# Stage 4 of a four-layer kernel: scale and shift of two layer norms, applied per partition in ScalarE's copy of the turned norm instead of in a second VectorE pass

## The chip, the cores and the metric

The kernel runs on one core of one Trainium2 chip. The metric is the device time of one execution in microseconds; lower is better. The time before is the median of three runs.

## The reference

x has 4 batches of 1024 tokens with 256 features. Four layers follow one another, each `x = layernorm(x + layer(x))`: an attention block, a gated feed-forward block, a selective-scan block (`L1_attn`), and a mixture of eight experts. The change touches the scan block alone. What is computed there, per batch:

```
nx = layernorm(x) * ln1_g + ln1_b
x_proj, gate = split(nx @ in_W + in_b)
mixed = conv1d(x_proj, width 3, per feature) + dw_b
dt = softplus(mixed @ dt_W + dt_b); bt, ct = tanh(mixed @ b_W + b_b), tanh(mixed @ c_W + c_b)
state = exp(dt * a) * state + dt * bt * mixed          # over the 1024 tokens
y = (ct * state + d_skip * mixed) * sigmoid(gate)
x2 = x + y @ out_W + out_b
h = layernorm(x2) * ln2_g + ln2_b
x3 = x2 + gelu(h @ f1_W + f1_b) @ f2_W + f2_b
```

The gains and shifts ln1_g, ln1_b, ln2_g, ln2_b have one value for each of the 256 features.

## The kernel before, in words

The program has five stages, divided by meeting points of all engines. Each engine has its own written-out order of work, and semaphores with running counts tie the engines together (`now(per, n, k)` is the k-th count of batch n where a batch makes `per` of them; `before` the same for the batch ahead of it). Stages 1 and 2 are the attention, stage 3 the rest of the first layer and the feed-forward, stage 4 the scan block (from about 1475 to 1970 us in the profile), stage 5 the experts.

In stage 4 a batch of 1024 tokens is worked on at a time, as 8 tiles of 128 tokens by 256 features. It passes through three norms:

- The *first norm* (`first_dve`, line 1516) of the batch's input. TensorE turns it (`flip8(0, norm_a, ...)` in `first_pe`, line 2056), so that features lie on partitions and tokens in the free dimension. ScalarE copies the turned norm from PSUM to `T_a` (`first_act`, line 1068, the copy at line 1071), and the projections with in_W read `T_a`.
- The *second norm* (`second_dve_1`, line 1569) of x2. It is turned in the same way (`second_pe`, line 2094), copied to `T_b` (`turned_act`, line 1117, the copy at line 1119), and read by the projection with f1_W (`up_pe`).
- The *last norm* (`second_dve_2`, line 1575), which has no gain and shift. It is the block's output and, turned and copied once more by `turned_act`, the input of the router's logits.

The first two are made by the helper `scaled_normal` (line 1389): statistics of the 8 tiles (line 1392), mean and variance (1396), variance plus epsilon (1398), then **pass one**, (x - mean) * gain for each tile (1402), then a wait for POOL's power (variance to the -1/2), then **pass two**, times that, plus shift (1407). Gain and shift are 128 x 256 tiles, since features lie in the free dimension; they come by broadcasting loads. The last norm is made by `normal` (line 1411): the same statistics (1414, 1418, 1420), then the wait for POOL's power, then one pass, (x - mean) * power (1425). Stage 3 has norms of both sorts, on 4 tiles, with POOL's power at line 704 and its additions at lines 710 and 712.

The order of one step of stage 4, which overlaps the second half of batch b with the first half of batch b + 1 (`step4_dve` and its like on the other engines):

- VectorE: second norm of b; the first half of the expert choice of b - 1 (`top_first`); convolution of b + 1 (1527, 1529); `top_second` of b - 1; the elementwise parts of the scan of b + 1 (1537, 1541, 1543); first norm of b + 2 where there is one; the scan (1551) and gating (1558, 1560) of b + 1; the addition (1580) and the last norm of b; the addition for x2 of b + 1 (1567).
- TensorE: first turn and in_W projections of b + 1; the expert count of b - 1; the second turn of b; the projections for the scan of b + 1 (`scan_pe_1`, `scan_pe_2`, by the helper's line 2052); f1_W and f2_W of b (2052, 2113); out_W of b + 1 (2090); the last turn and the logits of b.
- ScalarE: `first_act` of b + 1; the copy of the second turn of b; the activations for the scan of b + 1; gelu of b (1125); the decay of b + 1 (1102); the copy of the last turn of b.
- POOL: in `second_pool_1` (line 787) the power for the second norm of b (helper line 762) and straight after it two additions of 128 x 2048 elements, which prepare the residual (792, 794); the products for the scan of b + 1 (773, 778); the power for the first norm of b + 2; sending the rows of b - 1 to the experts' buffers by indirect DMA, eight for each of the two choices (757), in front of and behind the product with the state (785); the power for the last norm.

A prologue does the first norms of batches 0 and 1 and the scan half of batch 0. The last step has no scan beside it.

The small weights of stage 4 are loaded by SP's queue at the start of stage 3 (lines 579 to 591), ahead of the clearing of the experts' row buffer (594) and of the loop that loads the third and later chunks of stage 3; `W5_IN` is the count that their semaphore reaches.

## Time and profile before

| | |
|---|---|
| median of 3 runs | 2253.52 us (2252.44 to 2256.57) |
| profiled execution | 2254.64 us, span 2252.9 us |
| mean granted clock of TensorE | 0.917 of full |
| busy share: TensorE, VectorE, ScalarE, POOL | 81%, 64%, 49%, 14% |
| stage 4 | about 1475 to 1970 us of the span |

The profile is of one execution. Its rows give the start of a group of instructions from the span's start, the time it took, the engine, the line of the kernel, the operation with the shapes of output and input, and how many there were; in brackets stands the idle time before it and what ended that. DVE is VectorE, ACT ScalarE, PE TensorE, PEld its weight load, SPq the queue of SP.

### The profile page before, as it was taken

What the parts mean: (1) busy time and instruction counts of PE and PEld (TensorE: products, weight loads), DVE (VectorE), ACT (ScalarE), POOL (GpSimd) and SP (SyncE); (2) the same over time, 40 slices, a digit from 0 to 9 for tenths busy, and PEclk for the clock granted to TensorE, in tenths of its full rate; (3) what the DMA queues carried; (4) which work ended last, traced back from release to release, by engine and by line L of the source; (5) the groups of instructions that cost most, each with busy time, mean ns of one, the idle gap of its engine ahead of it and who ended that gap; (6) DMA issues with size and microseconds to landing.
All of it is one profiled execution on the core that took longest, in us unless ns stands there. A gap on an engine that the chain in (4) does not pass through costs nothing.

```text
span 2252.9 us, 29524 instructions
## 1 busy us (share of the span) xinstructions
PE 1829.6 (81%) x8694; PEld 1067.5 (47%) x8787; DVE 1447.1 (64%) x2605; ACT 1112.7 (49%) x1612; POOL 314.7 (14%) x224
## 2 busy tenths in 40 slices
PE   7965799999999999996699999963888785639883
PEld 5641355555555554554455655532463535425552
DVE  4875688888888888883466776445585646311113
ACT  3545799999999999994111111121414140111113
POOL 0000000000000000000111121002332635322222
PEclk9986999999999999998799999976989897759997
DMA  4652211211112111113501011000010201033345
GB/s 129 174 144 91 96 64 59 64 63 63 62 63 66 61 63 62 59 47 86 168 10 47 9 52 32 10 28 0 19 38 19 76 17 54 6 113 94 95 99 163
DMA packets 183548, 149.99 MB, mean 67 GB/s; under 512 B 88327, under 2 KB 155263, under 8 KB 183492
## 3 DMA queue, kind: packets, MB, share of 16 engines
q1 hardware_dynamic: 175140, 140.67, 20.4%
q0 software_dynamic: 7680, 8.56, 2.0%
q8 instruction: 27, 0.44, 0.1%
q14 instruction: 29, 0.24, 0.0%
q10 hardware_dynamic: 672, 0.07, 0.0%
HBM read 94.96 MB, written 54.44 MB: 66 GB/s over the span
## 4 chain that ended last, share of the span: by engine, by line
PE 39%; issue 22%; DVE 18%; ACT 9%; POOL 5%; SPq 4%; DMA 1%; DVEq 1%; POOLq 0%; ACTq 0%
PE banks L1877 8%; PE banks L2192 5%; PE banks L1822 5%; PE banks L2052 4%; DVE arena L1337 4%; PE banks L1835 4%; ACT arena L953 3%; PE banks L1857 3%; DVE arena L1353 3%; PE banks L2198 2%; DVE arena L1402 2%; POOL x_by_expert L757 2%; ACT arena L932 1%; PE banks L1846 1%; PE banks L1759 1%
## 5 line engine op out<-in xcount | busy, mean ns | idle before, releaser
L1337 DVE SCALAR_TENSOR_TENSOR arena<-arena,banks 128x1024 f32<-128x1024 f32 x256 | 310.2, 1219 | 70.5 <-ACT arena L953 59.9
L1353 DVE CUSTOM_DVE_ANT_0 arena<-arena,banks 128x1024 f32<-128x1024 f32 x256 | 306.7, 1219 | 24.0 <-PE banks L1877 8.5
L967 ACT ACTIVATE arena<-arena 128x1024 f32<-128x1024 f32 x256 | 291.9, 1144 | 21.2 <-DVE arena L1353 19.5
L953 ACT ACTIVATE arena<-banks 128x1024 f32<-128x1024 f32 x256 | 261.6, 1028 | 50.9 <-PE banks L1857 37.5
L1822 PEld LDWEIGHTS banks<-arena 128*128 128x128 f32 x2048 | 231.7, 141 | 91.1 <-issue 64.3
L1822 PE MATMUL banks<-arena 128*128 128x128 f32 x2048 | 270.9, 275 | 3.5 <-ACT arena L932 1.3
L1877 PE MATMUL banks<-arena 128*128 128x512 bf16 x977 | 248.7, 383 | 27.6 <-DVE arena L1353 12.5
L2052 PE MATMUL banks<-arena 128*128 128x512 f32 x448 | 208.1, 625 | 28.3 <-DVE arena L1626 10.1
L932 ACT ACTIVATE arena<-banks 128x512 f32<-128x512 f32 x336 | 191.5, 599 | 12.5 <-PE banks L1822 12.5
L1857 PE MATMUL banks<-arena 128*128 128x512 bf16 x466 | 150.7, 399 | 49.5 <-DVE arena L1337 23.6
L1985 PE MATMUL banks<-arena 128*128 128x512 f32 x384 | 172.6, 600 | 3.4 <-ACT arena L1025 3.4
L1877 PEld LDWEIGHTS banks<-arena 128*128 128x128 bf16 x1024 | 85.0, 99 | 171.1 <-DVE arena L1353 78.6
L2052 PEld LDWEIGHTS banks<-arena 128*128 128x128 f32 x448 | 88.5, 200 | 143.8 <-issue 110.5
L1304 DVE COPY arena<-banks 128x512 f32<-128x512 f32 x176 | 118.2, 686 | 42.3 <-PE banks L1822 42.3
L1835 PE MATMUL banks<-arena 128*32 128x512 f32 x1024 | 137.0, 608 | 1.3 <-ACT arena L939 1.3
L691 POOL MEMSET arena<- 128x128 f32 x1 | 0.2, 205 | 878.2 <-SPq L410 878.2
L2192 PE MATMUL banks<-arena 128*128 128x512 f32 x256 | 114.3, 605 | 8.9 <-ACT arena L1165 8.9
L1985 PEld LDWEIGHTS banks<-arena 128*128 128x128 f32 x384 | 71.8, 192 | 90.4 <-issue 82.0
L1694 DVE TENSOR_TENSOR arena<-banks,arena 128x512 f32<-128x512 f32 x32 | 22.2, 692 | 139.8 <-ACT arena L1170 139.8
L1032 ACT ACTIVATE arena<-banks 128x512 f32<-128x512 f32 x48 | 28.7, 597 | 153.9 <-PE banks L1985 153.9
L1857 PEld LDWEIGHTS banks<-arena 128*128 128x128 bf16 x512 | 38.6, 103 | 125.5 <-DVE arena L1337 100.1
L1119 ACT ACTIVATE arena<-banks 128x2048 f32<-128x2048 f32 x8 | 15.0, 1878 | 155.4 <-PE banks L2046 155.4
(224 smaller groups left out, 2647.2 us busy)
## 6 DMA issues: line engine op xcount, KB each, us to landing
arena<-in_L_attn_x SPq DMA_DIRECT2D x16, 512.0 KB, 5.1
arena<-q_planes SPq DMA_DIRECT2D x64, 128.0 KB
arena<-k_planes SPq DMA_DIRECT2D x64, 128.0 KB
q_planes<-arena SPq DMA_DIRECT2D x16, 384.0 KB, 2.9
k_planes<-arena SPq DMA_DIRECT2D x16, 384.0 KB, 4.4
arena<-q_planes SPq DMA_DIRECT2D x32, 192.0 KB
arena<-k_planes SPq DMA_DIRECT2D x32, 192.0 KB
arena<-fq_planes SPq DMA_DIRECT2D x96, 48.0 KB
```

The source lines that it names most:

```text
L932: act.activation(pT[k // 4 % 2][:, 4 * h:4 * h + 4, (k % 4) * P:(k % 4 + 1) * P], bank(4 + h).rearrange("p (t n) -> p t n", t=4), ACT.Copy ...
L953: act.activation(sn[u % 2], bank(2 * (u % 2), 2), ACT.Sin, scale=SIN_SCALE).then_inc(sin_made, 1)
L967: act.activation(logits[:, u, :], logits[:, u, :], ACT.Exp, scale=-1.0, bias=nmax[:, u:u + 1], accum_out=rsum[:, u:u + 1]).then_inc(exp_ma ...
L1337: dve.scalar_tensor_tensor(out=logits[:, u, :], in0=sn[u % 2], scalar=10.0, in1=bank(2 * (u % 2), 2), op0=ALU.add, op1=ALU.mult).then_inc( ...
L1353: dve.tensor_tensor_reduce(out=logits[:, u, :], in0=logits[:, u, :], in1=bank(2 * (u % 2), 2), scale=1.0, scalar=3.0e38, op0=ALU.add, op1= ...
L1822: last = pe.transpose(bank(4 + part)[:, j * P:(j + 1) * P], logits[:, k, c:c + P], ident)
L1835: last = pe.matmul(bank(6)[HD * j:HD * (j + 1), :], v_pair[:, tt, HD * (q // 2):HD * (q // 2 + 1)], pT[q % 2][:, tt, :], start=(tt < 4), s ...
L1857: last = pe.matmul(bank(2 * (u % 2) + c), fq[hh][:, st * P:(st + 1) * P], fk[hh][:, c * 512:(c + 1) * 512], start=True, stop=True)
L1877: last = pe.matmul(bank(2 * (u % 2) + c), qs[hh][:, a, st * P:(st + 1) * P], ks[hh][:, a, c * 512:(c + 1) * 512], start=(a == 0), stop=(a ...
L1985: last = pe.matmul(bank(at + 2 * (m % 2)), w[:, k, m * P:(m + 1) * P], xpT[r][:, k, :], start=(k == 0), stop=(k == KD - 1))
L2052: last = pe.matmul(bank(at + c), w[:, k, m * P:(m + 1) * P], src[:, k, c * CH:(c + 1) * CH], start=(k == 0), stop=(k == KD - 1))
L2192: last = pe.matmul(bank(at + 2 * (m % 2)), w[:, k, m * P:(m + 1) * P], XT[:, k, :], start=(k == 0), stop=(k == KD - 1))
```

## The change

The gain and shift of the first two norms of stage 4 are no longer applied by VectorE. Both norms are made by `normal`, in one pass, and ScalarE's copy of the turned norm becomes two Identity activations, one for each half of the features, with the gain as its per-partition scale and the shift as its per-partition bias. The last turn's copy stays a plain Copy. The four broadcasting loads (128 KB each) become eight loads of a column of 128 values. VectorE makes one count less in each of the two norms, and all waits on `dve_f` and `dve_b` are renumbered (5 becomes 4, 11 becomes 10, and the positions behind the dropped one move down by one). What `scaled_normal` did ahead of its first pass (two waits that the output tile is free) `normal` does ahead of its only pass, behind the wait for POOL.

```diff
-W5_IN = 16 * (15 + 8 + 2 * 7)
+W5_IN = 16 * (11 + 8 + 2 * 11)
...
-        ln1g_b, ln1b_b, ln2g_b, ln2b_b, outb_b, f2b_b = (take(D) for _ in range(6))
+        outb_b, f2b_b = (take(D) for _ in range(2))
+        ln1g, ln1b, ln2g, ln2b = (take(KD) for _ in range(4))
...
-                             (ln1g_b, t["L1_attn_ln1_g"].partition_broadcast(P)), (ln1b_b, t["L1_attn_ln1_b"].partition_broadcast(P)),
-                             (ln2g_b, t["L1_attn_ln2_g"].partition_broadcast(P)), (ln2b_b, t["L1_attn_ln2_b"].partition_broadcast(P)),
...
-                for dst, src in ((tap_b, "dw_b"), (dt_b, "dt_b"), (b_b, "b_b"), (c_b, "c_b"), (a_neg, "a_log"), (skip, "d_skip")):
+                for dst, src in ((tap_b, "dw_b"), (dt_b, "dt_b"), (b_b, "b_b"), (c_b, "c_b"), (a_neg, "a_log"), (skip, "d_skip"),
+                                 (ln1g, "ln1_g"), (ln1b, "ln1_b"), (ln2g, "ln2_g"), (ln2b, "ln2_b")):
                     sp.dma_start(dst[:, k:k + 1], col(t["L1_attn_" + src], k)).then_inc(w5_in, 16)
...
-                pool.wait_ge(dve_b, before(11, n, 4))
+                pool.wait_ge(dve_b, before(10, n, 4))
...
-                pool.wait_ge(dve_b, now(11, n, 3))
+                pool.wait_ge(dve_b, now(10, n, 3))
                 power8(pool_b, var_b, rstd_b)
-                pool.wait_ge(dve_b, before(11, n, 10))
+                pool.wait_ge(dve_b, before(10, n, 9))
...
-                act.activation(flat2(T_a), bank(0, 4), ACT.Copy).then_inc(act_a, 1)
+                act.activation(T_a[:, 0], bank(0, 2), ACT.Identity, scale=ln1g[:, 0:1], bias=ln1b[:, 0:1])
+                act.activation(T_a[:, 1], bank(2, 2), ACT.Identity, scale=ln1g[:, 1:2], bias=ln1b[:, 1:2]).then_inc(act_a, 1)
...
-            def turned_act(i, r, k, m):
-                act.wait_ge(pe_b, now(8, 2 * i + r, k))
+            def scaled_act(i, r):
+                act.wait_ge(pe_b, now(8, 2 * i + r, 1))
+                act.activation(T_b[:, 0], bank(4, 2), ACT.Identity, scale=ln2g[:, 0:1], bias=ln2b[:, 0:1])
+                act.activation(T_b[:, 1], bank(6, 2), ACT.Identity, scale=ln2g[:, 1:2], bias=ln2b[:, 1:2]).then_inc(act_b, 1)
+
+            def turned_act(i, r):
+                act.wait_ge(pe_b, now(8, 2 * i + r, 7))
                 act.activation(flat2(T_b), bank(4, 4), ACT.Copy).then_inc(act_b, 1)
...
-                turned_act(i, r, 1, 1)
+                scaled_act(i, r)
...
-                turned_act(i, r, 7, 6)
+                turned_act(i, r)
...
-                then = step(dve_f, [now(5, n, 0)])
+                then = step(dve_f, [now(4, n, 0)])
                 dve.wait_ge(x5_in[r], 16 * (i + 1))
-                scaled_normal(then, xr[r], norm_a, ln1g_b, lambda j: ln1b_b, pool_f, now(1, n, 1), stats5, mom5, var5, rstd5, ST)
+                normal(then, xr[r], norm_a, pool_f, now(1, n, 1), stats5, mom5, var5, rstd5, ST)
...
-                then = step(dve_b, [now(11, n, 0)])
-                scaled_normal(then, x2, norm_b, ln2g_b, lambda j: ln2b_b, pool_b, now(4, n, 1), stats_b, mom_b, var_b, rstd_b, ST,
+                then = step(dve_b, [now(10, n, 0)])
+                normal(then, x2, norm_b, pool_b, now(4, n, 1), stats_b, mom_b, var_b, rstd_b, ST,
                        lambda: (dve.wait_ge(pe_b, before(8, n, 7)), dve.wait_ge(x3_out, 32 * (n + 1))))
```

## Rows read from the trace of the kernel before

**Rows 1.** The page: shares of the chain of work that ended last, by engine, whole span.
```profile
PE 39%; issue 22%; DVE 18%; ACT 9%; POOL 5%; SPq 4%; DMA 1%; DVEq 1%; POOLq 0%; ACTq 0%
```

**Rows 2.** Stage 4: busy us by engine PE, PEld, DVE, ACT, POOL; clock; DMA share; GB/s.
```profile
1475.00:1970.00 495.00, 350.79 (x1118) 213.28 (x1118) 279.64 (x553) 128.66 (x108) 170.49 (x98) 0.84 0.08 28
```

**Rows 3.** VectorE's timeline, second norm of batch 0 (start, us, work [idle before <-releaser]).
```profile
1579.05 0.17 DVE L1398 TENSOR_SCALAR arena<-arena 128x8 f32<-128x8 f32 x1
1579.26 11.11 DVE L1402 SCALAR_TENSOR_TENSOR arena<-arena 128x256 f32<-128x256 f32 x8
1590.40 3.26 DVE L1407 SCALAR_TENSOR_TENSOR arena<-arena 128x256 f32<-128x256 f32 x8
```

**Rows 4.** Chain of work that ended last, inside the same norm.
```profile
1581.29 9.09 DVE arena L1402 x3
```

**Rows 5.** Timeline of POOL beside the same norm.
```profile
1579.30 1.64 POOL L762 TENSOR_TENSOR arena<-arena 128x8 f32<-128x8 f32 x1 [20.61 <-DVE arena L1398]
1580.90 4.14 POOL L792 TENSOR_TENSOR arena<-arena 128x2048 f32<-128x2048 f32 x1
1585.12 4.58 POOL L794 TENSOR_TENSOR arena<-arena 128x2048 f32<-128x2048 f32 x1
```

**Rows 6.** Timeline of VectorE in stage 3, a norm of one pass.
```profile
1389.92 4.73 DVE L1425 TENSOR_SCALAR arena<-arena 128x256 f32<-128x256 f32 x4 [1.12 <-POOL arena L704]
```

**Rows 7.** Timeline of POOL beside it.
```profile
1389.85 1.99 POOL L710 TENSOR_TENSOR arena<-arena 128x1024 f32<-128x1024 f32 x1
1391.80 2.05 POOL L712 TENSOR_TENSOR arena<-arena 128x1024 f32<-128x1024 f32 x1
```

**Rows 8.** Timeline of VectorE, stage 4, last norm of batch 0.
```profile
1662.72 0.17 DVE L1420 TENSOR_SCALAR arena<-arena 128x8 f32<-128x8 f32 x1
1664.72 2.68 DVE L1425 TENSOR_SCALAR arena<-arena 128x256 f32<-128x256 f32 x8 [1.82 <-POOL arena L762]
```

**Rows 9.** Timeline of VectorE, first norms of batches 0, 1 and 2.
```profile
1479.44 0.17 DVE L1398 TENSOR_SCALAR arena<-arena 128x8 f32<-128x8 f32 x1
...
1482.94 3.26 DVE L1407 SCALAR_TENSOR_TENSOR arena<-arena 128x256 f32<-128x256 f32 x8
...
1542.81 0.17 DVE L1398 TENSOR_SCALAR arena<-arena 128x8 f32<-128x8 f32 x1
...
1549.64 4.62 DVE L1551 TENSOR_TENSOR_SCAN arena<-arena 128x1024 f32<-128x1024 f32 x2
...
1636.19 0.17 DVE L1398 TENSOR_SCALAR arena<-arena 128x8 f32<-128x8 f32 x1
...
1643.03 2.29 DVE L1551 TENSOR_TENSOR_SCAN arena<-arena 128x1024 f32<-128x1024 f32 x1
```

**Rows 10.** Timeline of ScalarE, stage 4.
```profile
1489.97 1.88 ACT L1071 ACTIVATE arena<-banks 128x2048 f32<-128x2048 f32 x1 [13.81 <-PE banks L2046]
...
1629.21 2.12 ACT L1125 ACTIVATE arena<-banks,arena 128x1024 f32<-128x1024 f32 x2
...
1639.97 2.19 ACT L1102 ACTIVATE arena<-arena 128x1024 f32<-128x1024 f32 x2
```

**Rows 11.** Timeline of TensorE, scan projections beside batches 0 and 1.
```profile
1600.71 27.73 PE L2052 MATMUL banks<-arena 128*128 128x512 f32 x64 [2.27 <-DVE arena L1529]
...
1705.10 29.33 PE L2052 MATMUL banks<-arena 128*128 128x512 f32 x64 [5.03 <-DVE arena L1626]
```

**Rows 12.** Timeline of POOL, rows sent out in the steps of batches 1 and 2.
```profile
1757.16 4.66 POOL L785 TENSOR_TENSOR arena<-arena 128x1024 f32<-128x1024 f32 x2
...
1845.61 0.97 POOL L757 DMA_INDIRECT x_by_expert<-arena  x1 [0.31 <-issue]
1846.89 2.96 POOL L757 DMA_INDIRECT x_by_expert<-arena  x1 [0.30 <-issue]
```

**Rows 13.** TensorE in one stretch: length, busy us (instructions), granted clock, DMA share, GB/s.
```profile
1492.00:1497.40 5.40, 5.40 (x9) 0.68 0.00 0
```

**Rows 14.** Queue of SP at the start of stage 3.
```profile
1078.34 0.43 SPq L591 DMA_DIRECT2D arena<-in_L_attn_dw_b  x1
```

More of the change, by code:

```diff
@@ L620, in keep @@
             def keep(i, r):
-                sp.wait_ge(dve_b, now(11, 2 * i + r, 10))
+                sp.wait_ge(dve_b, now(10, 2 * i + r, 9))
                 sp.dma_start(x_all[:, bass.ds(ST * (2 * i + r), ST), 0:D], norm_b).then_inc(x3_out, 16)
@@ L765, in first_pool @@
                 n = 2 * i + r
-                pool.wait_ge(dve_f, now(5, n, 3))
+                pool.wait_ge(dve_f, now(4, n, 3))
                 power8(pool_f, var5, rstd5)
@@ L796, in second_pool_2 @@
             def second_pool_2(i, r):
-                pool.wait_ge(dve_b, now(11, 2 * i + r, 9))
+                pool.wait_ge(dve_b, now(10, 2 * i + r, 8))
                 power8(pool_b, var_b, rstd_b)
@@ L1511, in _ @@
             dve.sem_inc(dve_a, 15)
-            dve.sem_inc(dve_f, 5)
-            dve.sem_inc(dve_b, 11)
+            dve.sem_inc(dve_f, 4)
+            dve.sem_inc(dve_b, 10)
             dve.wait_ge(w5_in, W5_IN)
@@ L1576, in second_dve_2 @@
                 n = 2 * i + r
-                then = step(dve_b, [now(11, n, 5)])
+                then = step(dve_b, [now(10, n, 4)])
                 dve.wait_ge(pe_b, now(8, n, 6))
@@ L1593, in top_first @@
                 over_e = lambda a: a[:, at].unsqueeze(2).to_broadcast([P, ST, E])
-                dve.wait_ge(dve_b, now(11, b, 11))
+                dve.wait_ge(dve_b, now(10, b, 10))
                 for best, s, mask, src in ((top1, s1, mask1, lg_all[:, at]), (top2, s2, mask2, rest6)):
@@ L2057, in first_pe @@
                 n = 2 * i + r
-                pe.wait_ge(dve_f, now(5, n, 5))
+                pe.wait_ge(dve_f, now(4, n, 4))
                 pe.wait_ge(dve_a, before(15, n, 15))
@@ L2095, in second_pe @@
                 n = 2 * i + r
-                pe.wait_ge(dve_b, now(11, n, 5))
-                pe.wait_ge(dve_b, before(11, n, 11))
+                pe.wait_ge(dve_b, now(10, n, 4))
+                pe.wait_ge(dve_b, before(10, n, 10))
                 flip8(4, norm_b, pe_b)
@@ L2118, in turn_pe @@
                 n = 2 * i + r
-                pe.wait_ge(dve_b, now(11, n, 10))
+                pe.wait_ge(dve_b, now(10, n, 9))
                 flip8(4, norm_b, pe_b)
```

## The prediction

> **What bounds the kernel now.** I read the page's chain first: no engine holds the end alone, TensorE has 39% of it, VectorE 18%, POOL 5%, and 22% is time in which an engine waits for nothing the profile shows [rows 1]. So the question is which engine carries the end in the stretch that the change touches. Stage 4 takes 495 us, and in it TensorE is busy for 351 us, VectorE for 280 us, ScalarE for 129 us [rows 2]: the end passes from engine to engine, and a shorter instruction counts only where it stands on that chain. The timelines then give it place by place.
>
> *The second norm of a batch is on the chain.* Its variance is ready at 1579.05 + 0.17 = 1579.22; pass L1402 starts at 1579.26 and takes 11.11 us, pass L1407 ends at 1590.40 + 3.26 = 1593.66 [rows 3]. So norm end minus variance is 14.44 us. The chain runs through it [rows 4]: three tiles of L1402 hold 9.09 us of the end. The reader should see why eight equal tiles need 11.11 us where the same pass needs 3.27 us elsewhere (1479.65 to 1482.94, [rows 9]): POOL runs the power for this norm from 1579.30 to 1580.94, then at once its two wide additions, 4.14 and 4.58 us, until 1589.70 [rows 5]. One VectorE tile sticks behind each. VectorE goes on with the convolution, and TensorE's scan projections wait for that for 2.27 us [rows 11]. The other three batches have the same pattern, 11.1 us each.
>
> *The first norm* of batch 0 is on the chain alone (nothing else has started), that of batch 1 stands ahead of the scan of batch 0, and that of batch 2 ahead of the scan of batch 1; see below.
>
> **The change part by part.** Eight norms lose one pass, four of each kind. In its place the one pass left needs POOL's power first, where the old first pass ran beside it. A one-pass norm with nothing beside it shows the new length: variance ready 1662.89, pass from 1664.72 to 1667.40 [rows 8], so 4.51 us.
> - *First norm, batch 0.* Before: 1479.61 to 1486.20 [rows 9], 6.59 us. After 4.51. Saved 2.1 us, all on the chain.
> - *First norm, batch 1.* Variance 1542.98, the scan of batch 0 starts 1549.64 [rows 9]: 6.66 against 4.51 plus a step of 0.03, saved 2.1 us; VectorE itself is what the scan waits for.
> - *First norm, batch 2.* Without the pass it would end at 1636.36 + 4.51 = 1640.87, but the scan also needs ScalarE's decay, ready at 1639.97 + 2.19 = 1642.16 [rows 10]. The scan moves from 1643.03 [rows 9] to about 1642.25: 0.8 us. What is late next is the decay.
> - *First norm, batch 3.* Here POOL has rows of batch 0 to send out, and its product with the state (1757.16, [rows 12]) comes after the scan is over: POOL is late, and it starts sending after the power, whose time doesn't change. Saved 0.
> - *Second norms.* The new pass starts just behind POOL's additions. The row nearest to this is in stage 3: there POOL's power is also followed by two additions, starting 1389.85, and the one-pass norm of four tiles starts 0.07 us after, at 1389.92, and takes 4.73 us [rows 6, 7], twice stuck, ending 0.80 us after the second addition (1393.85). Seven norms of stage 3 stand like that, the other six within 0.2 us of it. So here: two tiles stick until 1589.70, four more than in stage 3 follow at 2.68/8 = 0.335 us each: 1589.70 + 0.80 + 1.34 = 1591.84 against 1593.66. Saved 1.8 us, not the 3.3 us of a pass, and four times that is 7.3 us. Bounds: 0 if the room behind it is not there; 9.9 us if the pass goes before the additions (second rival). I take 1.8, the row of the same order of work.
> - *Is TensorE ready that much earlier?* Beside batch 0 it waits 2.27 us [rows 11], minus 0.24 us for the slower ScalarE copy ahead of it: 2.0 us of room for 1.8. Beside batch 1 it waits 5.03 us, batch 2 alike. ScalarE's padded copy (L1075), which the convolution reads, is there before the norm's new end in every step. Batch 3 has no scan beside it.
> - *ScalarE.* One activation of 2048 columns, 1.88 us, becomes two of 1024 with pointers; two such back to back took 2.12 us, and 2.19 us with a pointer as scale [rows 10]. Cost 0.24 us (bounds 0.24 and 0.31), eight times. On the chain it stands twice: behind the first norm of batch 0, and in the last step, where TensorE and ScalarE have only the second norm to do: 0.5 us. Elsewhere it lies beside the norm or ahead of a wait of ScalarE for TensorE; with batch 0's room gone it would cost 0.24 more. Identity (L1075, L1084) already runs in stage 4 beside the same functions without a table load of its own, so none is added.
> - *Queue of SP.* Four broadcast loads go, eight column loads come in stage 3. Each issue is 0.43 us [rows 14] and a short gap; four more make some 1.9 us more of issue ahead of the clearing of the row buffer and of the loads for the third chunk. Those loads are wanted tens of us later, and stage 4's wait is for a sum of small transfers long landed. I take 0; bounds 0 and 1.9 us.
> - *Waits.* The semaphore counts are renumbered; the test that the second norm's output is free now stands after POOL's power, and was satisfied by then already. VectorE's wait for the power keeps nothing waiting but its own pass. 0.
>
> *A rule weighed.* One of POOL's sends took 2.96 us, the one before it 0.97 us [rows 12]; VectorE ran a two-input instruction (L1541) beside the long one, so that kind disturbs a send already. The first norm of batch 3 lies beside the first of eight such sends, and POOL is late there. The removed pass was of the two-input kind, the new one has one input, and I take their disturbance as equal: 0. Bound: the new pass holds back POOL for its whole 2.68 us [rows 8], and the end by as much. The Trainium skill (SBUF — State Buffer, Who interferes with whom) says that a one-source instruction in the two-port mode keeps POOL from writing descriptors, and infers that a two-tensor one does not. By that rule the sum would lose the 2.7 us, 2244.4 us; by the trace 2241.7. On the second half row and page differ, and the row decides.
>
> **Sum.** 2.1 + 2.1 + 0.8 + 0 + 7.3 - 0.5 = 11.8 us. The profiled execution took 2254.64 us (span 2252.9), 1.1 us above the median 2253.52; from it 2242.8, from the median 2241.7. I give 2241.7. A measurement of this kernel can tell about 0.2%, 4.5 us, from no change.
>
> **The rivals.**
> - *The second norms' gain is hidden.* If TensorE is still busy with the next batch's projections, or ScalarE late, when the convolution ends, only 5.0 minus 0.3 = 4.7 us of the first norms is left: 2248.8 us. For it: only 0.2 us of room in batch 0. Against it: 5.03 us beside batch 1 [rows 11]. Losing batch 0 alone gives 2243.5. Chance of the whole: 0.05.
> - *VectorE wins the race.* The power's end releases both VectorE and POOL's own addition. If the pass gets in first, it ends 4.51 us after the variance, not 14.44: 9.9 us a batch, capped by TensorE's waits at 2.0 and 5.0 and 5.0, so 2.0 + 5.0 + 5.0 + 9.7 + 5.0 - 0.3 = 26.4 us: 2227.1. Against it: POOL was first in all seven cases of stage 3, by 0.07 us [rows 6, 7]. Chance 0.06. The same section of the Trainium skill says that the one to issue first keeps the port for its whole instruction. By that rule, the race decides all of this case's 26 us, and the trace agrees with it in stage 3.
> - *Slower: TensorE's clock.* Nine matmuls took 5.40 us at a mean granted clock of 0.68, 600 ns each [rows 13]; at the full clock 64 took 27.73 us, 433 ns each [rows 11]. That is nearly in proportion, so at the lower of the two levels, 1.2 GHz, a scan projection stretch of 64 would cost some 27.7 us more (estimate). If a shifted pause lets the clock be low through one such stretch, the result is about 2269; it decides from 43% of one stretch, 11.8 of 27.7. Against it: the pauses ahead of these stretches get shorter, not longer. The same rows speak a little for the other way: beside batch 1 the stretch takes 29.33 us, 1.6 more than beside batch 0, behind the longer pause of 5.03 us; with a shorter pause up to 3.2 us may come back in two steps. Chance of slower 0.03.
> - *POOL's sends are held up* by the new pass in the first norm of batch 3, as bounded above: 2244.4 us, the same sign, inside the range. For it: a send stretched to 2.96 us. Against it: the pass it replaces was longer and disturbed too. Chance 0.10.
> - *The change doesn't do what it says:* a second norm's pass that is gone but waits as long as before gives no change, 2253.5 us. Stage 3's rows exclude it but for some stray effect. Chance 0.02.
>
> **How the numbers follow.** Forecast 0.74, sends held up 0.10, hidden 0.05, race 0.06, clock 0.03, nothing 0.02. The range reaches up to 2246.0 (sends 2.7 us later, batch 0's 1.8 lost) and down to 2237.5 (3.2 us of clock given back and 1 us of noise). The race's 2227 and the slower case stay outside. Faster: 0.74 + 0.10 + 0.06 and 0.03 of the hidden case, which lies at the border of 0.2%, 0.93; same: 0.02 of it and the 0.02 of no effect, 0.04; slower: 0.03.
>
> **What would show it.** The second norms: no L1407 pass, one pass of eight tiles of some 10.9 us, with two tiles of over 4 us; its end 12.6 us after the variance. The first norm of batch 0: 4.5 us. ScalarE: pairs of about 2.1 us. TensorE's pause beside batch 0 shrinks to about 0.2 us, beside batch 1 to about 3.4 us. POOL's additions as long as before. I am wrong if a pass of 2.7 us stands ahead of the additions, if TensorE goes from batch 0's projections to the scan's without a pause and late, or if stages 3 or 5 change by over 1 us.

## The result, and the profile after

The changed kernel takes 2242.32 us (median of 5 runs, 2240.78 to 2243.91) against 2254.66 us before (median of 5, 2252.44 to 2256.57). The ratio is 0.9947, 95% interval 0.9935 to 0.9959: 12 us, or half a per cent, faster. A second set of 5 runs of the same file gave 2242.49 us, ratio 0.9949 (0.9936 to 0.9963). The profiled execution has a span of 2240.6 us, 12.3 less than before.

The page's chain by engine, after:

```profile
PE 40%; issue 24%; DVE 16%; ACT 9%; POOL 5%; SPq 4%; DMA 1%; DVEq 1%; POOLq 0%; ACTq 0%
```

VectorE's share went from 18% to 16% [rows 1]; TensorE's is 40%. The places that the change touches answer to [rows 3 to 12] as follows. VectorE's timeline, the first norms of batches 0, 1 and 2 (the pass of the first, and the scans that follow the other two):

```profile
1482.32 2.67 DVE L1431 TENSOR_SCALAR arena<-arena 128x256 f32<-128x256 f32 x8 [1.90 <-POOL arena L762]
...
1546.44 4.62 DVE L1557 TENSOR_TENSOR_SCAN arena<-arena 128x1024 f32<-128x1024 f32 x2
...
1637.28 4.62 DVE L1557 TENSOR_TENSOR_SCAN arena<-arena 128x1024 f32<-128x1024 f32 x2 [1.39 <-ACT arena L1103]
```

Each pass is one of 2.67 us. The scan of batch 0 starts straight behind the norm of batch 1, as before; the scan of batch 1 now waits 1.39 us for ScalarE's decay; before, the decay was ready ahead of VectorE [rows 9, 10].

VectorE and POOL beside the second norm of batch 0:

```profile
1578.05 10.36 DVE L1431 TENSOR_SCALAR arena<-arena 128x256 f32<-128x256 f32 x8 [1.81 <-POOL arena L762]
1588.44 0.81 DVE L1533 TENSOR_SCALAR arena<-arena 128x1024 f32<-128x1024 f32 x1
```

```profile
1576.32 1.64 POOL L762 TENSOR_TENSOR arena<-arena 128x8 f32<-128x8 f32 x1 [20.83 <-DVE arena L1426]
1577.91 3.81 POOL L792 TENSOR_TENSOR arena<-arena 128x2048 f32<-128x2048 f32 x1
1581.81 4.51 POOL L794 TENSOR_TENSOR arena<-arena 128x2048 f32<-128x2048 f32 x1
```

The pass of eight tiles takes 10.36 us, not the 2.67 of the same pass above: POOL's two additions lie beside it. They are shorter than before, 3.81 and 4.51 us against 4.14 and 4.58 [rows 5]; before, a two-input tile was under way when the first one started, and that this is the reason was not tested. The norm ends 12.17 us after its variance (1576.24), not 14.44.

TensorE's scan projections beside batches 0, 1 and 2:

```profile
1595.83 27.63 PE L2058 MATMUL banks<-arena 128*128 128x512 f32 x64
...
1697.45 29.43 PE L2058 MATMUL banks<-arena 128*128 128x512 f32 x64 [2.31 <-DVE arena L1632]
...
1808.91 30.65 PE L2058 MATMUL banks<-arena 128*128 128x512 f32 x64 [3.42 <-DVE arena L1632]
```

Beside batch 0 TensorE now goes on without a pause (the row has no idle time): it is ready only then. The pauses beside batches 1 and 2 shrank from 5.03 us [rows 11] to 2.31 and 3.42 us, and are still there. The 64 projections behind them did not get shorter: 29.43 and 30.65 us, where before they took 29.33 us [rows 11] and, beside batch 2, 29.43 us:

```profile
1817.54 29.43 PE L2052 MATMUL banks<-arena 128*128 128x512 f32 x64 [5.03 <-DVE arena L1626]
```

The length goes with the granted clock: it is 1.00 in the stretches of 27.63 and 27.73 us, 0.94 in those of 29.33 and 29.43, and 0.90 in that of 30.65.

ScalarE's pair, and POOL's sends in the step of batch 1:

```profile
1488.76 1.21 ACT L1071 ACTIVATE arena<-banks,arena 128x1024 f32<-128x1024 f32 x1 [11.80 <-PE banks L2052]
1489.87 1.20 ACT L1072 ACTIVATE arena<-banks,arena 128x1024 f32<-128x1024 f32 x1
```

```profile
1736.92 1.20 POOL L757 DMA_INDIRECT x_by_expert<-arena  x1 [0.20 <-issue]
1738.43 0.98 POOL L757 DMA_INDIRECT x_by_expert<-arena  x1 [0.30 <-issue]
...
1743.56 2.11 POOL L757 DMA_INDIRECT x_by_expert<-arena  x1 [0.30 <-issue]
...
1749.29 4.67 POOL L785 TENSOR_TENSOR arena<-arena 128x1024 f32<-128x1024 f32 x2
```

A scaled activation takes 1.20 us where one with a bias alone takes 1.11 [rows 10]. The sends beside the new one-input pass (1736.83 to 1739.53 on VectorE) took 1.20 and 0.98 us, where the three beside the two old passes had taken 1.29, 1.19 and 1.27 us; the one of 2.11 us lies beside the scan, a two-input instruction.

Comparing the starts of the same work in both traces gives a *jump* at each norm, the time by which the work behind it moved up in relation to the work ahead of it. A positive jump is time gained there. All numbers are us, worked out from the timelines as (start before - start in this run) behind the norm, less the same ahead of it. The columns stand for the runs of the next section:

| place | after | after, again | first norms only | again | second norms only | passes doubled (m) | g |
|---|---|---|---|---|---|---|---|
| stage 4's start | -0.80 | -3.29 | -1.58 | +0.17 | +1.14 | -1.34 | -2.23 |
| first norm, batch 0 | 1.58 | 1.58 | 1.58 | 1.59 | 0.00 | 1.58 | 1.58 |
| first norm, batch 1 | 2.11 | 2.11 | 2.11 | 2.11 | -0.01 | -0.72 | 2.11 |
| second norm, batch 0 | 1.89 | 1.87 | 0.01 | 0.00 | 2.26 | 1.85 | 1.87 |
| first norm, batch 2 | 0.77 | 0.77 | 0.77 | 0.77 | 0.03 | -0.71 | 0.78 |
| second norm, batch 1 | 2.28 | 2.28 | 0.00 | 0.00 | 1.93 | 1.90 | 4.72 |
| first norm, batch 3 | 0.32 | 0.33 | 0.32 | 0.32 | -0.93 | 0.31 | 0.32 |
| second norm, batch 2 | 2.29 | 2.28 | -0.04 | -0.06 | 2.29 | 2.29 | 5.68 |
| second norm, batch 3 | 2.03 | 1.99 | 0.02 | 0.01 | 2.17 | 1.85 | 9.70 |
| sum of the eight | 13.3 | 13.2 | 4.8 | 4.7 | 7.7 | 8.4 | 26.8 |
| whole span | 12.3 | 9.8 | 1.6 | -0.1 | 10.3 | 11.9 | 31.2 |

The jumps of one kernel repeat to 0.04 us. Stage 4's start does not: stages 1 to 3 hold no part of the change but loads, and in both traces of the changed kernel nearly all of the difference is there 250 us into the span. TensorE's stretches between the norms differ too, above all from kernel to kernel. A jump can hold some of that as well, where such a stretch lies inside it.

### The profile page after: what moved, and what is told of

Its sections match the earlier page's. It is cut to its first block, busy times and chain, and to the rows that moved or that the text cites. A ratio compares the mean times of both kernels' runs of the same rounds, so it can differ in the third digit from the quotient of the medians.

```text
span 2240.6 us, 29565 instructions
## 1 busy us (share of the span) xinstructions
PE 1842.3 (82%) x8787; PEld 1069.2 (48%) x8787; DVE 1416.0 (63%) x2541; ACT 1115.9 (50%) x1620; POOL 312.2 (14%) x224
## 4 chain that ended last, share of the span: by engine, by line
PE 40%; issue 24%; DVE 16%; ACT 9%; POOL 5%; SPq 4%; DMA 1%; DVEq 1%; POOLq 0%; ACTq 0%
PE banks L1883 8%; PE banks L2198 5%; PE banks L1828 5%; DVE arena L1343 4%; PE banks L1841 4%; PE banks L2058 4%; ACT arena L953 3%; PE banks L1863 3%; DVE arena L1359 3%; PE banks L2204 2%; DVE arena L1431 2%; ACT arena L932 1%; PE banks L1852 1%; PE banks L2096 1%; POOL x_by_expert L757 1%
## 5 line engine op out<-in xcount | busy, mean ns | idle before, releaser
L1883 PE MATMUL banks<-arena 128*128 128x512 bf16 x1024 | 259.3, 384 | 22.2 <-DVE arena L1359 12.1
L1863 PE MATMUL banks<-arena 128*128 128x512 bf16 x512 | 161.0, 398 | 45.3 <-DVE arena L1343 23.6
L1431 DVE TENSOR_SCALAR arena<-arena 128x256 f32<-128x256 f32 x160 | 107.9, 742 | 43.0 <-POOL arena L762 24.3
```

The lines of the kernel that those rows point to most:

```text
L1863: last = pe.matmul(bank(2 * (u % 2) + c), fq[hh][:, st * P:(st + 1) * P], fk[hh][:, c * 512:(c + 1) * 512], start=True, stop=True)
L1883: last = pe.matmul(bank(2 * (u % 2) + c), qs[hh][:, a, st * P:(st + 1) * P], ks[hh][:, a, c * 512:(c + 1) * 512], start=(a == 0), stop=(a ...
```

## The experiments

**First norms only (a), twice.** The part of the diff for `first_dve` and `first_act`, applied to the kernel before; the second norms stay as they were.

```diff
-                scaled_normal(then, xr[r], norm_a, ln1g_b, lambda j: ln1b_b, pool_f, now(1, n, 1), stats5, mom5, var5, rstd5, ST)
+                normal(then, xr[r], norm_a, pool_f, now(1, n, 1), stats5, mom5, var5, rstd5, ST)
...
-                act.activation(flat2(T_a), bank(0, 4), ACT.Copy).then_inc(act_a, 1)
+                act.activation(T_a[:, 0], bank(0, 2), ACT.Identity, scale=ln1g[:, 0:1], bias=ln1b[:, 0:1])
+                act.activation(T_a[:, 1], bank(2, 2), ACT.Identity, scale=ln1g[:, 1:2], bias=ln1b[:, 1:2]).then_inc(act_a, 1)
```

> Only the first norms are changed; the second ones keep both passes and the plain copy. Theory (the gain is the pass taken off the chain, norm by norm): 1.6 us at the first norm of batch 0, 2.1 at batch 1, 0.8 at batch 2, 0 to 0.4 at batch 3, so 4.5 to 5.0 us below before, about 2249.5. Rival (the gain comes from where TensorE's clock happens to change, not from the passes): the result is anywhere within 4 us of before, and the offsets to before do not jump at the first norms.

> The same kernel as the run a, once more, to see whether its missing 4 us are a property of this kernel. Its trace had 4.8 us of gain at the first norms and lost them at TensorE's stretches. Theory (where the clock falls is set by how this kernel's pauses lie, so it repeats): again within 2 us of before, and the same stretches slow. Rival (chance): 3 to 5 us below before.

Measured: 2252.92 us against 2252.73, ratio 0.9998 (0.9987 to 1.0009), and the second time 2250.64 against 2253.77, ratio 0.9984 (0.9974 to 0.9994). The jumps are all there, 4.8 and 4.7 us in the two traces, and yet the runs gain -0.2 and 3.1 us. The loss lies between the norms. TensorE's 32 matmuls for the logits of batch 0, before, in run a and in its repeat:

```profile
1671.39 4.46 PE L2128 MATMUL banks<-arena 128*128 128x8 f32 x32 [1.97 <-ACT arena L1119]
```

```profile
1668.47 6.63 PE L2130 MATMUL banks<-arena 128*128 128x8 f32 x32 [1.97 <-ACT arena L1121]
```

```profile
1666.90 6.57 PE L2130 MATMUL banks<-arena 128*128 128x8 f32 x32 [1.97 <-ACT arena L1121]
```

And the window from 1664 to 1675 us of each, in the same order (length, busy us, granted clock):

```profile
1664.00:1675.00 11.00, 7.38 (x54) 0.96 0.56 188
```

```profile
1664.00:1675.00 11.00, 8.50 (x49) 0.72 0.57 191
```

```profile
1664.00:1675.00 11.00, 9.03 (x49) 0.65 0.57 191
```

The same matmuls took 4.46, 6.63 and 6.57 us, at a mean granted clock of 0.96, 0.72 and 0.65 in that window. So the jumps hold, and the time is a second thing: between the jumps the two traces of run a lose 1.6 and 5.0 us (whole span less sum less start), the two of the changed kernel 0.2 each. Neither of the two expectations of the repeat (within 2 us of before; 3 to 5 us below) can be called right: 3.1 us, interval 1.4 to 5.9. The slow stretch of batch 0 came again; others came only in one of the two traces.

**Second norms only (b).** The other half of the diff.

```diff
-                scaled_normal(then, x2, norm_b, ln2g_b, lambda j: ln2b_b, pool_b, now(4, n, 1), stats_b, mom_b, var_b, rstd_b, ST,
+                normal(then, x2, norm_b, pool_b, now(4, n, 1), stats_b, mom_b, var_b, rstd_b, ST,
...
-                turned_act(i, r, 1, 1)
+                scaled_act(i, r)
```

> Only the second norms are changed. Theory: 1.9 us in batch 0 (TensorE is ready only then), 2.3 us in each of batches 1 to 3, less 0.4 us for ScalarE's pair in the last step: 8.3 us below before, about 2246. My prediction's term, 7.3 - 0.24 = 7.0, would give 2247.5. Rival (clock): no jump of 2.3 us at each second norm. The two halves alone add up to the whole, 12.3 us, within 2 us, if the norms are independent.

Measured: 2245.73 us, ratio 0.9969 (0.9957 to 0.9981), 7.0 us below before where 8.3 was expected. The jumps at the second norms are 2.3, 1.9, 2.3 and 2.2 us, 8.7 in all. In batch 0 it is more than the 1.9 expected, since in this trace TensorE was ready earlier and waited 3.15 us there. At batch 3's first norm, which is unchanged here, one of POOL's sends beside the scan took 2.78 us in this trace, 1.86 before. The halves' medians add up to 6.8 and 10.1 us with the one or the other set of a, where the whole gave 12.3, so by the times they do not add up within the 2 us expected; the jumps at the changed norms do (4.8 + 8.7 = 13.5 against 13.3).

**The passes of the first norms doubled (m).** In the changed kernel, behind each first norm VectorE makes its pass once more into tiles that nobody reads.

```diff
                 then(last)
+                if va is var5:
+                    for h in range(0, 8, 4):
+                        for j in range(4):
+                            last = dve.tensor_scalar(extra[:, j, :], src[:, h + j, :], mo[:, h + j, 0:1], rs[:, h + j:h + j + 1], ALU.subtract, ALU.mult)
+                        last.then_inc(extra_made, 1)
...
```

> The changed kernel, where VectorE makes the pass of each first norm a second time, into tiles that nobody reads, behind the norm itself: 2.8 us more of VectorE's time in each batch. Theory (where first norms stand on the chain): 0 in batch 0 (TensorE goes on with the norm), 2.8 in batch 1, 1.4 in batch 2 (the scan waits 1.39 us for the decay now), 0 in batch 3 (POOL is late): 4.2 us above the changed kernel in the offsets of the trace. Rival (the first norms are not on the chain, as the missing gain of the run a could mean): no step in the offsets at any batch.

VectorE's timeline there, the first norm of batch 1 with its double and the scan of batch 0:

```profile
1544.30 2.67 DVE L1435 TENSOR_SCALAR arena<-arena 128x256 f32<-128x256 f32 x8 [1.83 <-POOL arena L764]
1547.01 2.80 DVE L1440 TENSOR_SCALAR arena<-arena 128x256 f32<-128x256 f32 x8
1549.84 2.29 DVE L1568 TENSOR_TENSOR_SCAN arena<-arena 128x1024 f32<-128x1024 f32 x1
```

The scan starts 2.83 us later behind its norm. By the table the doubled pass costs 0, 2.83, 1.48 and 0.01 us in batches 0 to 3, where 0, 2.8, 1.4 and 0 were expected; the median is 2245.67 us, ratio 0.9966 (0.9955 to 0.9976), 3.3 us above the changed kernel. The profiled execution, the fastest of its eight, hides this in its span: the projections beside batch 2 took 27.73 us behind a pause of 2.17 us, not 30.65. So batch 0's norm is followed by TensorE alone, batch 1's stands before the scan, batch 2's has 1.39 us of room, and batch 3's is off the chain.

**ScalarE's pair undone (e).** The changed kernel with the plain copies. It leaves out gain and shift of both norms.

```diff
-                act.activation(T_a[:, 0], bank(0, 2), ACT.Identity, scale=ln1g[:, 0:1], bias=ln1b[:, 0:1])
-                act.activation(T_a[:, 1], bank(2, 2), ACT.Identity, scale=ln1g[:, 1:2], bias=ln1b[:, 1:2]).then_inc(act_a, 1)
+                act.activation(flat2(T_a), bank(0, 4), ACT.Copy).then_inc(act_a, 1)
...
-                act.activation(T_b[:, 0], bank(4, 2), ACT.Identity, scale=ln2g[:, 0:1], bias=ln2b[:, 0:1])
-                act.activation(T_b[:, 1], bank(6, 2), ACT.Identity, scale=ln2g[:, 1:2], bias=ln2b[:, 1:2]).then_inc(act_b, 1)
+                act.activation(flat2(T_b), bank(4, 4), ACT.Copy).then_inc(act_b, 1)
```

> The changed kernel, with ScalarE's two scaled activations put back to one plain copy of 2048 columns; gain and shift of both norms are left out altogether. Theory: 0.42 us comes back at each place on the chain (first norm of batch 0, second norm of batch 3; TensorE's wait behind the copy is 2.39 us in the changed kernel and 1.97 before), so 0.8 to 1.2 us, about 2241.3. Rival (ScalarE's share was the reason why the first norms bring little): 3 us or more come back.

Measured: 2237.31 us, ratio 0.9920 (0.9904 to 0.9936), 5 us below the changed kernel where 1 was expected. At the norms the gain is 2.01 for 1.58 us, 2.25 for 1.89 and 2.75 for 2.03: 1.5 us in all. The span of this trace is 3.1 us shorter than that of the changed kernel, so 1.6 us more, the sum of gains and losses at TensorE's stretches: 2.9 us came back between the last norm of batch 1 and the second of batch 2, 1.0 us was lost ahead of that, between the second norm of batch 1 and the first of batch 3. Some 2 us of the 5 stand in no trace. By its size the rival's number came true, by its place it did not.

**POOL's additions wait for the pass (c), or for the convolution behind it (g, d).** In c the changed kernel's two additions wait for the second norm's end; in g also for the next batch's convolution.

```diff
-                pool.wait_ge(dve_b, before(10, n, 9))
+                pool.wait_ge(dve_b, now(10, n, 4))
```

```diff
-                pool.wait_ge(dve_b, before(10, n, 9))
+
+            def adds_pool(i, r, scan):
+                n = 2 * i + r
+                pool.wait_ge(dve_b, now(10, n, 4))
+                if scan:
+                    pool.wait_ge(dve_a, now(15, n + 1, 6))
+                else:
+                    pool.wait_ge(top6, (TOP_A + TOP_B) * n)
...
                 second_pool_1(i, r)
+                adds_pool(i, r, scan)
```

> The changed kernel, but POOL's two additions also wait until the second norm's pass has ended. Theory (POOL's additions hold back the pass: 10.4 us instead of 2.7): the pass takes 2.7 us, and the additions now lie beside the expert choice and the convolution, whose two-input instructions are held back in turn. Batch 0 gains 0 (TensorE and the padded copy bound it), batches 1 and 2 gain 0 to 3 us, batch 3 0 to 3 us: 0 to 6 us below the changed kernel. Rival (the pass is slow by itself at this place, say for its tile addresses or VectorE's wait): the pass still takes over 10 us, and the time is as in the changed kernel or longer.

> The changed kernel, but POOL's two additions wait until the convolution of the next batch has ended (in the last step: until the expert choice of the batch before has). Theory: the second norm's pass takes 2.7 us and nothing on the chain is held back. Batch 0: 0 gain; batch 1: 2.3 us and batch 2: 3.4 us, TensorE's whole pauses there; batch 3: 7.6 us. Together 13 us below the changed kernel, about 2229. Rival (the additions do not hold the pass): no gain in any step.

Measured: c 2243.89 us, ratio 0.9963 (0.9949 to 0.9976), within the noise of the changed kernel; g **2220.32 us**, ratio 0.9856 (0.9841 to 0.9871), 22 us below it. VectorE and POOL of c at batch 0:

```profile
1580.79 2.67 DVE L1431 TENSOR_SCALAR arena<-arena 128x256 f32<-128x256 f32 x8 [1.81 <-POOL arena L762]
1588.03 4.47 DVE L1533 TENSOR_SCALAR arena<-arena 128x1024 f32<-128x1024 f32 x1 [4.56 <-ACT arena L1076]
```

```profile
1583.55 3.81 POOL L792 TENSOR_TENSOR arena<-arena 128x2048 f32<-128x2048 f32 x1 [2.85 <-DVE arena L1431]
1587.43 4.51 POOL L794 TENSOR_TENSOR arena<-arena 128x2048 f32<-128x2048 f32 x1
```

The pass is 2.67 us now, so POOL's additions had held it. But the first instruction of the convolution, 0.81 us elsewhere, takes 4.47 us behind the second addition; in batches 1 to 3 the expert choice is held in the same way (in batch 1, two instructions of 0.23 us take 3.68 and 4.56). Nothing is gained (jumps 1.78, 2.19, 2.20 and 2.11 us): here it cost the same whether the additions held the pass or what came behind it. VectorE, POOL and TensorE of g at batch 1:

```profile
1677.83 2.67 DVE L1439 TENSOR_SCALAR arena<-arena 128x256 f32<-128x256 f32 x8 [1.81 <-POOL arena L762]
...
1685.65 0.81 DVE L1541 TENSOR_SCALAR arena<-arena 128x1024 f32<-128x1024 f32 x1 [1.84 <-ACT arena L1084]
```

```profile
1692.74 3.81 POOL L799 TENSOR_TENSOR arena<-arena 128x2048 f32<-128x2048 f32 x1 [15.01 <-DVE arena L1543]
1696.63 4.52 POOL L801 TENSOR_TENSOR arena<-arena 128x2048 f32<-128x2048 f32 x1
```

```profile
1694.86 1.92 PE L2060 MATMUL banks<-arena 128*128 128x128 f32 x16
1696.61 27.63 PE L2066 MATMUL banks<-arena 128*128 128x512 f32 x64
...
1802.09 27.63 PE L2066 MATMUL banks<-arena 128*128 128x512 f32 x64
```

The additions lie where VectorE has nothing on the chain to do, and TensorE goes from the second turn to the scan projections without a pause, beside batch 2 (the last row) as well. The jumps at the second norms are 1.87, 4.72, 5.68 and 9.70 us, that is 0, 2.4, 3.4 and 7.7 more than in the changed kernel, as expected to 0.1 us. That makes 13.5 us of the 18.9 by which this trace's span is shorter than that of the changed kernel. TensorE's stretches between the jumps give 6.8 more (the projections take 27.63 us in both places, not 29.43 and 30.65), and 1.4 us went by the later start of stage 4. The profiled execution is the slowest of the four of g; the 3 us between 18.9 and 22 stand in no trace.

The same place for the additions in the kernel before, with both passes:

> The kernel before, with both passes in both norms, but POOL's two additions placed as in the run g (behind the next batch's convolution). Theory: a second norm then ends 6.6 us after its variance, not 14.4. Batch 0 gains 2.0 us (TensorE is ready only then), batches 1 and 2 gain up to TensorE's pause of 5.0 us each, batch 3 gains 7.8 us: 19.8 us below before, about 2233, and 1 to 3 us more where TensorE's clock no longer falls in the pauses. Against the run g that leaves the one-pass norms worth what they take off a free chain: first norms 4.8, batch 3's second norm 2.1 less 0.4: some 6.5 us, and little in batches 1 and 2, where TensorE is ready only so early in both. Rival (the additions' place matters only together with the one-pass norm): under 5 us below before.

Measured: 2227.51 us (median of 4, 2220.19 to 2228.21), ratio 0.9872 (0.9854 to 0.9890), 26 us below before where I expected 20 and 1 to 3 for the clock. The jumps at its second norms are 2.5, 7.8, 6.3 and 7.8 us where 2.0, 5.0, 5.0 and 7.8 were expected: in batches 0 to 2 TensorE had more room than its pauses before, and whether its clock gave it was not taken apart. Against g the one-pass norms are worth 7.2 us by the medians, 6.5 expected. So the additions' place is worth more than the change itself, with or without it.

**Who is first at the port (k, k2).** The expectations speak of the port of the prediction's second rival: what makes VectorE and POOL wait for each other. A memset of 128 columns on POOL (k), or two of 1024 (k2), stand between the power and the additions.

```diff
+                pool.memset(spare, 0.0)
```

```diff
+                for q in range(2):
+                    pool.memset(spare, 0.0).then_inc(spare_made, 1)
+                    pool.wait_ge(spare_made, 2 * n + q + 1)
```

> The changed kernel, with one memset of 128 columns (0.2 us) on POOL between the power and the two additions, so that the one pass of a second norm is under way when the first addition starts. It tests the price of my second rival. As I wrote it: whoever is first keeps the port for its whole work, the pass takes 2.7 us, 22 us are gained. Theory now: the port is held for one instruction, and VectorE's pass is eight of them, so an addition gets in after one or two tiles and the rest is held back twice all the same; the pass still takes 10 to 10.8 us and the time is within 2 us of the changed kernel.

> As the run k, whose short memset left the first addition and the first tile within 0.01 us of each other; now two memsets of 1024 columns that wait for each other stand between the power and the additions, some 1 to 2 us. Theory (the port is held for one instruction): three to six of the eight tiles go through in 0.335 us each, then one tile is held back behind each addition, and what is left follows: the pass takes 9 to 11 us and ends later than in the changed kernel by about the delay, up to 1.5 us a batch, so 1 to 4 us above the changed kernel. My second rival as written (the first to come keeps the port for all its work): the pass takes 2.7 us and the time falls by 13 us or more.

k measured 2244.43 us, ratio 0.9958 (0.9944 to 0.9973). Its jumps at the second norms, 2.1 us three times and 1.7, are those of the changed kernel to 0.3 us. It settles little: pass and addition started within 0.01 us.

```profile
1580.65 10.51 DVE L1433 TENSOR_SCALAR arena<-arena 128x256 f32<-128x256 f32 x8 [1.81 <-POOL arena L763]
```

```profile
1580.66 3.81 POOL L794 TENSOR_TENSOR arena<-arena 128x2048 f32<-128x2048 f32 x1
```

In k2 (2248.78 us, ratio 0.9976, 0.9967 to 0.9985) the pass starts 1.92 us ahead of the additions. The pass, POOL beside it, and the second, third and fourth tile one by one:

```profile
1579.65 11.78 DVE L1436 TENSOR_SCALAR arena<-arena 128x256 f32<-128x256 f32 x8 [1.81 <-POOL arena L764]
```

```profile
1579.50 1.99 POOL L794 MEMSET arena<- 128x1024 f32 x2
1581.57 3.81 POOL L797 TENSOR_TENSOR arena<-arena 128x2048 f32<-128x2048 f32 x1
1585.45 4.53 POOL L799 TENSOR_TENSOR arena<-arena 128x2048 f32<-128x2048 f32 x1
```

```profile
1580.52 1.11 DVE L1436 TENSOR_SCALAR arena<-arena 128x256 f32<-128x256 f32 x1
```

```profile
1581.55 3.97 DVE L1436 TENSOR_SCALAR arena<-arena 128x256 f32<-128x256 f32 x1
```

```profile
1585.45 4.68 DVE L1436 TENSOR_SCALAR arena<-arena 128x256 f32<-128x256 f32 x1
```

Two tiles go through in the lead, each held behind a memset for about 1 us (the first took 0.95), then one behind each addition, 3.97 and 4.68 us, and four of 0.40 us follow, 0.33 apart. Each of POOL's four instructions holds one tile, whoever started first. The pass takes 11.78 us where 9 to 11 were expected, and the kernel is 6.5 us slower than the changed one, more than the 1 to 4 expected; the jumps at the second norms, 0.86, 0.88, 0.87 and 0.45 us, have 5.4 of it. My expectation of three to six free tiles was wrong: the memsets, which read nothing, hold this pass too. But [rows 3 to 5] had said the main thing already: there the old first pass led the additions by 1.64 us, had five tiles through, and was held all the same.

**The kernel before, held back (j).** Two memsets ahead of stage 4's first norm.

```diff
+            dve.memset(gl, 0.0)
+            dve.memset(T_b, 0.0)
             first_dve(0, 0)
```

> The kernel before, with two memsets of 6144 columns in all on VectorE ahead of the first norm of stage 4; all else waits for them. It asks what a mere shift does to TensorE's clock later on. If the clock in stages 4 and 5 does not depend on where the work falls, the time grows by just what the memsets take in the trace, some 3 to 6 us. If it does, the growth differs from that by 2 us or more, and the offsets to before change at stretches of TensorE and nowhere else.

```profile
1473.33 3.47 DVE L1667 MEMSET arena<- 128x4096 f32 x1 [4.08 <-issue]
1477.18 1.76 DVE L1668 MEMSET arena<- 128x2048 f32 x1 [0.37 <-issue]
1478.86 2.64 DVE L1392 BATCH_NORM_STATS2 arena<-arena 128x6 f32<-128x256 f32 x8
```

In the kernel before, the statistics of the first norm start 4.65 us behind stage 3's last pass (1471.26 to 1475.91), here 10.99 us behind it (1467.87 to 1478.86): the memsets hold stage 4 back by 6.3 us. The time grows from 2253.77 to 2258.84 us, 5.1, ratio 1.0024 (1.0016 to 1.0033). The difference is under the 2 us that the expectation names, but the trace, which is of the fastest of the twelve executions, shows that a shift can change a stretch. The logits of batch 0, and then of batch 2 before and here:

```profile
1674.18 4.46 PE L2130 MATMUL banks<-arena 128*128 128x8 f32 x32 [1.97 <-ACT arena L1119]
```

```profile
1892.22 6.99 PE L2128 MATMUL banks<-arena 128*128 128x8 f32 x32 [1.97 <-ACT arena L1119]
```

```profile
1893.38 5.14 PE L2130 MATMUL banks<-arena 128*128 128x8 f32 x32 [1.97 <-ACT arena L1119]
```

At batch 0, where run a loses, the matmuls take 4.46 us as before: this shift does not bring the loss about. Between the norms this trace gives back 3.6 us in all, nearly all of it around the logits of batch 2. The scan projections beside batches 0 to 2 stay within 0.2 us of before.

**The changed kernel once more.**

> The changed kernel once more. Theory: 11 to 13 us below before; the same jumps at the norms (1.6, 1.9, 2.1, 2.3, 0.8, 2.3, 0.3, 2.0 in the order of time) as in its first trace, while what lies between them may differ with TensorE's clock by 2 us a stretch. Rival: the jumps differ from trace to trace.

Measured 2242.49 us; the jumps are in the table, equal to 0.04 us.

## Why the prediction was right, point by point

2241.7 us was forecast, 2242.3 measured; the mechanism was that of the forecast, and its sum of 11.8 us stands against 13.3 us at the norms and -1.0 us elsewhere. That the two times agree to 0.6 us is in part luck: the norms gave 1.5 us more than the sum, and stage 4's later start (0.8 us) and TensorE's stretches (0.2 us) took most of that back.

- *First norms.* 2.1, 2.1, 0.8 and 0 us forecast; 2.0 (1.58, with 0.43 for ScalarE), 2.11, 0.77 and 0.32 measured, each at its place. The runs a and m show all four.
- *Second norms, 1.8 us each.* The step was right that POOL's additions would hold two tiles, and the runs c, g and k2 show it. The size was a little low: 2.3 us, mostly since the additions themselves ended 0.4 us earlier behind the variance, which I had taken as fixed. In batch 0 TensorE's room cut it to 1.89: 2.27 us, less 0.42 for ScalarE where I had taken 0.24.
- *ScalarE.* The term mis-sized most: 0.24 us a pair, measured 0.42 us in TensorE's wait (2.39 for 1.97 us). I had priced an activation with two pointers by rows with one. The Trainium skill (ScalarE: Activation LUTs, What ACT_TABLE_LOAD costs) puts each pointer at about 93 ns; the trace agrees, 1.20 us with scale and bias against 1.11 us with a bias alone.
- *SP's queue* reached the issue behind the clearings 1.4 us later (1093.45, 1094.85). VectorE's addition ahead of stage 3's first norm started 0.85 us later (1077.63, 1078.48), and the pass of a norm 33 us on was late by the same 0.85 (1110.26, 1111.11), so nothing waited in between. 0 fits the traces; no run tested it alone.
- *The rule on descriptors* gave 2.7 us less. The sends beside the new pass took 1.20 and 0.98 us, and POOL's product came 0.3 us earlier behind the norm's variance, not 2.7 later. The row had decided rightly; that the two passes disturb alike was not quite so, since the old ones stretched three sends to 1.2 us and more: the eight sends took 10.20 us for 10.57 before, about the 0.32 us gained there.
- *The second rival's price was wrong*, whatever its chance. I let the pass keep the port for all its eight tiles, when it is held instruction by instruction; k2 shows it, and [rows 3 to 5] did. Most of the 26 us it named can be had, though, by the way of run g, which I did not see: move the additions away.
- *TensorE's clock.* I forecast no cost and up to 3.2 us given back. In the changed kernel its stretches cost 0.2 us in all, the sum of larger ones of both signs; in run a 1.6 and 5.0 us; in g they gave back 6.6. The step was wrong that a shorter pause gives clock back: behind 2.31 and 3.42 us for 5.03, the projections took 29.43 and 30.65 us for 29.33 and 29.43. They came down to 27.63 us only in g, where there is no pause.
- *The signs named.* Right were the one pass of eight tiles with two held (10.36 us; the tiles took 3.83 and 4.67), the first norm of batch 0 (4.6 us) and stages 3 and 5, which changed by under 0.3 us each. The norm ended 12.17 us after its variance, not 12.6; POOL's additions were not as long as before; ScalarE's pair took 2.31 us, not 2.1; the pause beside batch 1 was 2.31 us, not 3.4 (3.42 beside batch 2). TensorE did go on without a pause beside batch 0, which was one half of a sign of being wrong, but not late: its projections moved up by 1.89 us.

What stays open is why the clock falls at the logits of batch 0 in run a and not before. Shown is that it falls there in both traces, and that the one shift tried, j's, does not bring it about; the cause is not.

## What to carry to other kernels

Look for what holds an instruction before counting its length: a dropped pass of 3.3 us was worth 2.3, and moving the two POOL additions beside it 7.7 where nothing else was in the way (batch 3), since each of POOL's instructions held one of VectorE's to its own end. Moving the holder only helps where the instructions that it then holds are off the chain; one step behind the norm gained nothing, behind the convolution 22 us. Compare two traces by jumps at the changed places; a median also carries what the clock does in between, several us here, and can hide a gain that is there.

## What the runs showed of the hardware that I had not expected

- POOL's memset, which reads nothing, holds a one-input pass of VectorE as an addition does: tiles of 0.95 and 1.11 us for 0.40 in k2.
- The additions last 3.81 and 4.51 us beside a held one-input pass, 4.14 and 4.58 us beside the two-input one (batch 0).
- Behind a pause of TensorE the work can take longer: the 64 scan projections took 27.63 us behind none, 27.73 behind 2.27 us [rows 11], 29.43 behind 2.31, 30.65 behind 3.42, and 29.33 behind 5.03 [rows 11], at a granted clock of 1.00, 1.00, 0.94, 0.90 and 0.94. The length of the pause alone does not order them.
